# Feed-forward weights of the next layer issued in four parts instead of thirteen transfers together

**Profile.** One profiled execution on the slowest core, in us unless ns is written; L12 is line 12 of the kernel. 1 busy time (PEld: TensorE's weight loads), 2 busy tenths in 40 slices (PEclk: granted clock), 3 DMA queues, 4 the chain that ended last, 5 costly groups with the idle time before them and its releaser, 6 DMA issues. The chain is left out here.

```text
span 2106.8 us, 52514 instructions
## 1 busy us (share of the span) xinstructions
PE 1869.6 (89%) x20373; PEld 1362.4 (65%) x20373; DVE 1665.7 (79%) x2496; ACT 1372.5 (65%) x2231; POOL 1209.0 (57%) x996
## 2 busy tenths in 40 slices
PE   4166689999999999998999998999998999999994
PEld 2144456767776677676777776777776677767774
DVE  7986578888886888887888886888886888878874
ACT  3043367777775777776777776777776777767763
POOL 2224376666665666665666665666665666656641
PEclk7598899999999999999999999999999999999998
DMA  0002022223222223222223222223223232222220
GB/s 26 11 0 83 1 59 70 62 54 80 72 70 55 64 57 90 65 60 65 59 58 85 71 53 64 60 62 82 72 50 71 55 79 72 71 55 60 57 61 21
DMA packets 95219, 124.23 MB, mean 59 GB/s; under 512 B 28012, under 2 KB 42288, under 8 KB 95024
## 3 DMA queue, kind: packets, MB, share of 16 engines
q1 hardware_dynamic: 95024, 121.55, 22.9%
HBM read 20.03 MB, written 1.05 MB: 10 GB/s over the span
## 5 line engine op out<-in xcount | busy, mean ns | idle before, releaser
L1409 POOL TENSOR_TENSOR local_roped<-local_roped,local_turned 128x1024 f32<-128x1024 f32 x192 | 453.9, 2364 | 167.2 <-DVE local_roped L1466 152.1
L1402 POOL TENSOR_TENSOR local_turned<-local_normed,local_tables 128x512 f32<-128x512 f32 x384 | 500.4, 1324 | 0.1
L1400 POOL TENSOR_TENSOR local_hold_p<-all_zero 128x1 f32<-128x1 f32 x192 | 117.5, 612 | 491.1 <-DVE local_normed L1460 485.6
L1454 DVE TENSOR_REDUCE local_sums<-local_squares 128x16 f32<-128x1024 f32 x192 | 233.3, 1215 | 191.8 <-ACT local_squares L1295 191.8
L1089 PE MATMUL psum<-front_wqkv,local_xs_t 128*128 128x512 f32 x768 | 370.8, 606 | 1.5 <-DVE local_probs L1508 0.8
L1098 PE MATMUL psum<-front_wqkv,local_xs_t 128*128 128x512 f32 x384 | 204.0, 613 | 64.3 <-DVE local_hid_t L1471 44.1
L1333 ACT COPY front_k_t<-psum 64x1024 f32<-64x1024 f32 x192 | 193.0, 1005 | 92.9 <-PE psum L1102 91.8
L1466 DVE TENSOR_TENSOR local_roped<-local_normed,local_tables 128x1024 f32<-128x1024 f32 x192 | 238.4, 1242 | 12.4 <-DVE local_normed L1460 4.2
L1460 DVE TENSOR_TENSOR local_normed<-psum,local_rnorm 128x1024 f32<-128x1024 f32 x192 | 231.2, 1204 | 11.4 <-ACT local_rnorm L1302 11.0
L1295 ACT ACTIVATE local_squares<-psum 128x1024 f32<-128x1024 f32 x192 | 196.4, 1023 | 52.3 <-PE psum L1089 49.9
L1370 ACT COPY local_q_t<-psum 128x1024 f32<-128x1024 f32 x96 | 97.2, 1013 | 193.5 <-PE psum L1102 193.5
(11 more groups left out here) (207 smaller groups left out, 3224.7 us busy)
## 6 DMA issues: line engine op xcount, KB each, us to landing
front_v_span<-local_v_rows SPq DMA_DIRECT2D x576, 128.0 KB, 2.4
front_v_span<-local_v_rows SPq DMA_DIRECT2D x380, 64.0 KB, 2.0
front_wqkv<-in_L_ffn_Wqkv SPq DMA_DIRECT2D x18, 512.0 KB, 3.7
front_wo<-in_L_ffn_Wo SPq DMA_DIRECT2D x6, 512.0 KB, 4.8
front_w<-in_L_ffn_W SPq DMA_DIRECT2D x6, 341.0 KB
rwkv_xin<-in_L_attn_x SPq DMA_DIRECT2D x2, 512.0 KB, 4.0
all_rotary<-in_rotary SPq DMA_DIRECT2D x1, 1024.0 KB, 6.7
out<-final_y SPq DMA_DIRECT2D x2, 512.0 KB, 3.2
```

What stands on the lines that cost most here:

```text
L1402: pool.tensor_tensor(heads(turned[:])[:, :, half:half + HALF], heads(normed[:, which, t.s, :])[:, :, HALF - half:HEAD_DIM - half], tab[:, ...
L1409: pool.tensor_tensor(roped[:, which, t.s, :], roped[:, which, t.s, :], turned[:], ALU.add).then_inc(roped_done, 1)
L1454: dve.tensor_reduce(sums[:, which, t.s, :], heads(squares[:, which, :]), AX.X, ALU.add).then_inc(summed, 1)
```

**Starting point.**

| | before |
|---|---|
| median of 3 runs | 2108.18 us |
| the profiled execution | 2108.58 us |
| its span | 2106.8 us |
| TensorE matmul (PE) busy | 1869.6 us, 89% |
| VectorE (DVE) busy | 1665.7 us, 79% |
| ScalarE (ACT) busy | 1372.5 us, 65% |
| GpSimd (POOL) busy | 1209.0 us, 57% |
| transfers' share of 16 DMA engines | 22.9% |

**Reference program.**

```python
def attn_layer(x, Wqkv, qs, ksc, Wo):          # 16 heads of 64, windows of 32 rows
    q, k, v = jnp.split(x @ Wqkv, 3, -1)
    q = l2norm(q) * qs; k = l2norm(k) * ksc
    q, k = rotary(q), rotary(k)
    return local_attention(q, k, v) @ Wo       # a window sees itself and the one before

def ffn_layer(x, g, bln, W1, b1, W2, b2):      # DIM_INNER = 341
    xn = (x - x.mean(-1)) / jnp.sqrt(x.var(-1) + 1e-05) * g + bln
    a, gate = jnp.split(xn @ W1 + b1, 2, -1)
    return a * jax.nn.gelu(gate, approximate=False) @ W2 + b2

for i in range(6):
    x = attn_layer(shift_tokens(x), Wqkv[i], q_scale[i], k_scale[i], Wo[i]) + x
    x = ffn_layer(shift_tokens(x), ln_g[i], ln_b[i], W1[i], b1[i], W2[i], b2[i]) + x
```

**Patch.**

`load_ffn` becomes four functions. `load_norm` (2 transfers, now counted on `scale_loaded`) stands behind the last `xn_t` of the layer, `load_up_bias` (6) behind its last hidden product, `load_up` (1) behind its last up product, `load_down` (3, two chunks of `W2` in one) behind its last down product. `move_values` of tile 22 stands between the biases and `load_up`. ScalarE waits for the norm's two vectors alone, TensorE as before for the rest.

```diff
--- before.py
+++ after.py
@@ -863,17 +863,25 @@
     def load_output(self, sp, l):
         sp.dma_start(self.wo[:], self.dram[3][l].rearrange("(c p) n -> p c n", p=P)).then_inc(self.wo_loaded, 16)
 
-    def load_ffn(self, sp, l):
-        ln_g, ln_b, W1, b1, W2, b2 = self.dram[4:]
-        sp.dma_start(self.w1[:], W1[l]).then_inc(self.ffn_loaded, 16)
+    def load_norm(self, sp, l):
+        ln_g, ln_b = self.dram[4:6]
+        sp.dma_start(self.g_col[:], ln_g[l].rearrange("(p o) -> p o", o=1)).then_inc(self.scale_loaded, 16)
+        sp.dma_start(self.b_col[:], ln_b[l].rearrange("(p o) -> p o", o=1)).then_inc(self.scale_loaded, 16)
+
+    def load_up_bias(self, sp, l):
         for i, (c, m) in enumerate(FFN1_CHUNKS):
-            sp.dma_start(self.w2[0:m, i, :], W2[l][c:c + m, :]).then_inc(self.ffn_loaded, 16)
             for g in range(2):
                 at = g * FFN1 + c
                 sp.dma_start(self.b1_col[0:m, 3 * g + i:3 * g + i + 1],
-                             b1[l][at:at + m].rearrange("(p o) -> p o", o=1)).then_inc(self.ffn_loaded, 16)
-        sp.dma_start(self.g_col[:], ln_g[l].rearrange("(p o) -> p o", o=1)).then_inc(self.ffn_loaded, 16)
-        sp.dma_start(self.b_col[:], ln_b[l].rearrange("(p o) -> p o", o=1)).then_inc(self.ffn_loaded, 16)
+                             self.dram[7][l][at:at + m].rearrange("(p o) -> p o", o=1)).then_inc(self.ffn_loaded, 16)
+
+    def load_up(self, sp, l):
+        sp.dma_start(self.w1[:], self.dram[6][l]).then_inc(self.ffn_loaded, 16)
+
+    def load_down(self, sp, l):
+        W2, b2 = self.dram[8:]
+        sp.dma_start(self.w2[:, 0:2, :], W2[l][0:2 * P, :].rearrange("(i p) d -> p i d", p=P)).then_inc(self.ffn_loaded, 16)
+        sp.dma_start(self.w2[0:LAST_ROWS, 2, :], W2[l][2 * P:FFN1, :]).then_inc(self.ffn_loaded, 16)
         sp.dma_start(self.w2[LAST_ROWS:LAST_ROWS + 1, 2, :], b2[l].rearrange("(o d) -> o d", o=1)).then_inc(self.ffn_loaded, 16)
 
     def load_first(self, sp):
@@ -886,11 +894,14 @@
         self.load_part(sp, 0, 2, self.wv_loaded)
         self.load_scales(sp, 0)
         self.load_output(sp, 0)
-        self.load_ffn(sp, 0)
+        self.load_norm(sp, 0)
+        self.load_up_bias(sp, 0)
+        self.load_up(sp, 0)
+        self.load_down(sp, 0)
 
     def narrow_mask(self, dve):
 
-        dve.wait_ge(self.scale_loaded, self.CONSTANTS + 96)
+        dve.wait_ge(self.scale_loaded, self.CONSTANTS + 128)
         dve.tensor_copy(self.consts.mask_b[:], self.consts.mask[:])
 
     def clear(self, pool):
@@ -962,7 +973,7 @@
         heads = lambda t: t.rearrange("p (h d) -> p h d", h=HEADS)
         by_head = lambda t: t.rearrange("p (h o) -> p h o", o=1).to_broadcast([P, HEADS, HEAD_DIM])
         K, Q = 0, 1
-        FFN_LOADS = 16 * 13
+        FFN_LOADS, SCALES = 16 * 10, 16 * 8
         HALF = HEAD_DIM // 2
 
         class Tile:
@@ -1069,12 +1080,19 @@
                     sp.wait_ge(wo_psum, NT * l + NT)
                     front.load_output(sp, l + 1)
                     move_values(Tile(l, 0, 18))
-                    for n in range(19, 22):
-                        both(Tile(l, 0, n))
+                    both(Tile(l, 0, 19))
+                    both(Tile(l, 0, 20))
+                    sp.wait_ge(xnt_ready, TILES * l + TILES)
+                    front.load_norm(sp, l + 1)
+                    both(Tile(l, 0, 21))
                     keep_values(Tile(l, 0, 22))
+                    sp.wait_ge(hid_done, 3 * TILES * l + 3 * TILES)
+                    front.load_up_bias(sp, l + 1)
+                    move_values(Tile(l, 0, 22))
+                    sp.wait_ge(up_psum, 2 * TILES * l + 2 * TILES)
+                    front.load_up(sp, l + 1)
                     sp.wait_ge(down_psum, TILES * l + TILES)
-                    front.load_ffn(sp, l + 1)
-                    move_values(Tile(l, 0, 22))
+                    front.load_down(sp, l + 1)
                 for n in range(7, NT):
                     both(Tile(DEPTH - 1, 0, n))
 
@@ -1355,7 +1373,7 @@
                         act.copy(probs_t[:], turn_ps.rearrange("p (c k) -> p c k", c=PAIRS)).then_inc(pt_ready, 1)
                     if pair(m4):
                         if m4.at % NT == 1:
-                            act.wait_ge(ffn_loaded, FFN_LOADS * m4.l + FFN_LOADS)
+                            act.wait_ge(scale_loaded, front.CONSTANTS + SCALES * m4.l + SCALES)
                         act.wait_ge(xnt_psum, m4.M + 1)
                         act.activation(xn_t[:], v_ps[:, 0:2 * P], ACT.Identity, scale=g_col[:, 0:1],
                                        bias=b_col[:, 0:1]).then_inc(xnt_ready, 1)
@@ -1422,14 +1440,14 @@
                     if p2:
                         add(p2, K, k_sin, k_cos, k_roped)
 
-                pool.wait_ge(scale_loaded, front.CONSTANTS + 96)
+                pool.wait_ge(scale_loaded, front.CONSTANTS + SCALES)
                 for j in range(TILES):
                     turn_table(j)
                 stages(step, -2)
                 with pool.Fori(0, DEPTH - 1) as l:
                     def next_table(j):
                         if j == 0:
-                            pool.wait_ge(scale_loaded, front.CONSTANTS + 96 * l + 192)
+                            pool.wait_ge(scale_loaded, front.CONSTANTS + SCALES * l + SCALES + 96)
                         turn_table(j)
 
                     for k in range(BODY, BODY + NT):
```

**Predicted.** TensorE is fullest, but at five layer boundaries ScalarE's wait for thirteen feed-forward transfers sets the pace. 5 x 8.5 = 42 us, taken as 41 because a little may come back, gives 2067 us; 8 times in 10 between 2060 and 2080.

**Effect.** Faster: a run takes 1.2% less time than it did.

The changed kernel takes 2084.6 us (2079.83 to 2087.32) against 2108.94 us of four runs before: a ratio of 0.9878, interval 0.9863 to 0.9893 (the two medians alone give 0.9885). By the medians that is 24 us, where 41 were forecast. The profiled execution took 2087.21 us.

What follows compares the result with a forecast made beforehand.

Steps and rivals of the forecast that it cites:

- Both waits of ScalarE: At layer boundaries: the wait before `xn_t` (43.6 us in five) and that for kept values (up to 4.3 us) both go.
- Two waits stood in a row: At most boundaries, after the `xn_t` wait, kept values wait up to 4.3 us for tile 22's moves, queued behind the loads.
- The failed step: Key copy to key copy at a boundary: 25.45 us against 16.96 two steps earlier; about 8.5 us, both waits included.
- Five times one boundary: Over the five layer boundaries: 5 x 8.5 = 42 us gained, with nothing of the load left on the path.
- The rival: One DMA queue: its four waits return about 9 us at each boundary; 2108 to 2115 us; within 0.3% 0.03, slower 0.02.

**Why the prediction was wrong: the wait had been hiding a jump.**

The change makes the kernel faster because ScalarE no longer stands at each layer boundary behind thirteen transfers issued together; it gains 24 us and not 41 because the jump back to the head of the layer loop falls at the same place, and the wait had covered a part of its cost. With the loop written out the kernel takes 2099.0 us before and 2065.0 us after the change, so the load wait alone is worth 34 us. That loop has five trips, so the engines jump back four times and run on past the fifth boundary; the four jumps cost 11 us beside the wait and about 20 us without it. The 8 to 10 us between these are what the change loses again by uncovering the jump.

- Both waits of ScalarE would go: right. The first, at the scaling of the normalised rows, fell from 43.6 us in five waits to none on a transfer, the second, for the kept values, from 20.9 to 2.3 us in all.
- Two waits stood in a row, the second because the value moves of tile 22 stood behind the loads: right. With only the two norm vectors loaded early the kernel took 2102.2 us, and the second wait grew from at most 4.3 to at most 6.2 us. With only the moves put ahead of the loads it took 2113.4 us, no gain: behind each of the four jumps VectorE then stood 5.3 to 5.4 us, where beside the wait it had stood 3.2 to 3.7 us.
- The failed step: the prediction put the whole 8.5 us by which a boundary's step is longer than the one "two steps earlier, with the same work" down to the waits, and expected all of it back; the jump had no term in the sum. The earlier step has the same work but no jump. At the boundary two things ran partly side by side, the wait and the jump; the wait was taken away, the jump stayed. After the change the two steps at each of the four boundaries with a jump still lose 4.1 to 6.8 us, 21.9 us in all; the fifth, without one, loses nothing.
- Five times one boundary: wrong in size as well. Over both of its steps the first had cost 9.4 us, the fifth 6.9, which had the loads but no jump. The fifth boundary's rows were there before the change and would have given 5 x 6.9 = 34.5 us for the waits alone, near the 34.0 us that the kernels with the loop written out then showed.
- The rival, that waits in the one DMA queue would hold up the moves and bring the stall back, did not come about: with the jump of TensorE, ScalarE and VectorE put two steps later, the two steps at the boundary took the ordinary 17.0 and 19.7 us with all loads in place.

**What to carry to other kernels.**

A wait that ends last may be standing on top of another cost; before pricing its removal, ask what the engines do meanwhile, and look for an instance of the same place that lacks one of the two (here the last trip of a loop). Compare the stalled step with one that has the same control flow, not only the same work. Where a loop's body is long, put the jump where engines wait anyway, or write the loop out.

**What the runs showed of the hardware.**

A jump back to the head of the loop over the layers, whose trip of 16 steps takes some 300 us, shows in the profiles as idle time with releaser "issue" before the engine's first instruction behind it. In the changed kernel PE stood 2.2 to 2.5 us and ACT 1.9 to 2.0 us at each of the four jumps. DVE stood 3.2 to 3.7 us in the kernel before, and 5.3 to 5.4 us with the moves of tile 22 put ahead of the loads. With the loop written out, none of these instructions stood more than 0.2 us in this way. The inner loop of two steps jumps back as well, twice a layer; in the changed kernel the two steps around such a jump took at most 37.0 us, against the ordinary 36.67.

The Trainium skill (Runtime: NRT & Kernel Launch, Instruction fetch mechanics) says that a taken branch whose target is not in the engine's current instruction window forces a fetch of the target before execution goes on. The traces agree with the place and the sign, and the durations above are theirs; whether the loop's head lay outside that window no run here shows directly. The instruction queues of the changed kernel moved 9 packets in the 30 us that begin at the first boundary's jump, and 4 in those from the fifth boundary, which has no jump (DMA queues from 674 to 704 us, then from 1871 to 1901 us: queue, packets, MB, share):

```profile
q8 instruction: 3, 0.05, 0.7%
q14 instruction: 6, 0.05, 0.6%
```

```profile
q8 instruction: 2, 0.03, 0.6%
q14 instruction: 2, 0.02, 0.2%
```

In the 30 us from 972, 1272 and 1572 us, at the other three jumps, they moved 8 each, 6 of them on q14.

Behind the stall the granted clock could fall too. After the 2.44 us in which PE stood at the second boundary it was 0.5 (1.2 GHz) from 976 to 978 us, and the output projection took 3.28 us (PE's timeline after the change, second boundary):

```profile
974.15 1.12 PE L1116 MATMUL psum<-front_wqkv,local_xs_t 128*128 128x512 f32 x2 [2.44 <-issue]
975.10 3.28 PE L1162 MATMUL psum<-front_wo,local_o_t 128*128 128x128 f32 x16
...
989.02 1.90 PE L1149 MATMUL psum<-front_v_span,local_probs_t 128*32 128x128 f32 x32 [1.98 <-DVE local_normed L1478]
990.86 1.89 PE L1120 MATMUL psum<-all_ident,local_roped 128*128 128x128 f32 x8
```

After 2.52 us at the first boundary it stayed at 2.4 GHz, and the same matmuls took 1.95 us:

```profile
676.36 1.12 PE L1116 MATMUL psum<-front_wqkv,local_xs_t 128*128 128x512 f32 x2 [2.52 <-issue]
677.32 1.95 PE L1162 MATMUL psum<-front_wo,local_o_t 128*128 128x128 f32 x16
```

This drop alone does not tell the boundaries apart: at the third and the fourth the output projection took 3.23 and 3.21 us, while the excess is 6.5 us at the one and 4.5 at the other. What goes with the larger excess is a second drop, after PE had waited for VectorE: 1.98 us at the second boundary (the last two rows above, 1.9 us each instead of 1.1) and 1.91 us at the third, with the clock at 0.5 from 990 to 992 and from 1290 to 1292 us. At the first PE waited for it 0.85 us and kept its clock, and at the fourth it did not wait for it at all; there the excess is 4.1 and 4.5 us. How the parts add up is open.
